# Attention stage: the place of the shared bank's products in TensorE's order

### What is the reference?

```python
xn = layernorm(x)
# attention, 16 heads of 128
q, k, v = (xn @ W.T for W in (Wq, Wk, Wv))            # per head
q = layer_norm(q * gamma + beta) * 128 ** -0.5
k = layer_norm(k * gamma + beta)
attn = where(causal, einsum('bqhd,bkhd->bhqk', q, k) ** 2, 0)
o = einsum('bhqk,bkhd->bqhd', attn, v) / (sum(attn, -1) + 1e-5)
attention = o @ Wo.T
# feed-forward, 8192 hidden
ffn = fwht(silu(xn @ W1.T) * (xn @ W3.T)) @ W2.T
out = x + attention + ffn
```

### What was edited?

Two things. A cm or vt product had as its earliest slot the one after the end of the group that completes its ych tile. It now has the second after it, and for y = 1 the third. The var products, placed relative to the cm products, move along; z products keep their slots. Within a slot, the product on bank_t now stands behind the value product where it had stood ahead of it. The two other engines walk the same plan, so their reads of bank_t move to the new slots too.

```diff
--- before.py
+++ after.py
@@ -73,7 +73,7 @@
 def plan_st():
 
     ends = {key: t[1] for key, t in HALF.items()}
-    todo = sorted((ends[(s, P_OF_Y[y])] + 1, s, y) for s in range(NS) for y in range(4))
+    todo = sorted((ends[(s, P_OF_Y[y])] + (3 if y == 1 else 2), s, y) for s in range(NS) for y in range(4))
     at = {last_step(h, tc) + 2 + A0: ("z", h, tc) for h in range(NHEAD) for tc in range(4)}
     used = set(at)
     for t, s, y in todo:
@@ -633,10 +633,10 @@
                 turn_x(t - 1)
             if 0 <= g < NSTEP:
                 score(g)
+            if 0 <= g - 3 < NSTEP:
+                value(g - 3)
             if t in ST:
                 shared(ST[t])
-            if 0 <= g - 3 < NSTEP:
-                value(g - 3)
             for s, p, d in GROUPS.get(t, ()):
                 products(s, p, d)
         pe_g.seen["last"] = pe_g.n
```

### Where does the old version spend its time?

One profiled execution on the slowest core, in us unless ns is written; L12 is line 12 of the kernel. 1 busy time (PEld: TensorE's weight loads), 2 busy tenths in 40 slices (PEclk: granted clock), 3 DMA queues, 4 the chain that ended last, 5 costly groups with the idle time before them and its releaser, 6 DMA issues.

```text
span 4109.6 us, 56715 instructions; the slowest of 8 cores (4084.3 to 4109.6 us)
## 1 busy us (share of the span) xinstructions
PE 3627.0 (88%) x17088; PEld 1631.9 (40%) x17088; DVE 1982.2 (48%) x3806; ACT 1218.5 (30%) x2178; POOL 178.6 (4%) x332
## 2 busy tenths in 40 slices
PE   1578888888886899999999999999995999999998
PEld 1233333333332344444444444444442444444444
DVE  4446556555655566666666666666660212011211
ACT  3345555555556222222222232222220000000000
POOL 0000000000000000000000000000000001000000
PEclk9799999999999999999999999999997999999999
DMA  5112122112211655555555555555548858995664
GB/s 155 39 24 39 29 37 45 32 30 39 39 31 33 121 116 124 124 128 134 134 134 116 124 116 122 126 131 134 134 108 279 279 207 278 270 291 209 241 220 149
DMA packets 209795, 526.07 MB, mean 128 GB/s; under 512 B 13408, under 2 KB 142432, under 8 KB 181344
## 3 DMA queue, kind: packets, MB, share of 16 engines
q0 software_dynamic: 45184, 167.79, 22.2%
q1 hardware_dynamic: 154816, 295.72, 21.9%
q10 hardware_dynamic: 9504, 58.92, 4.4%
HBM read 507.71 MB, written 148.90 MB: 160 GB/s over the span
## 4 chain that ended last, share of the span: by engine, by line
PE 70%; DVE 12%; issue 7%; DMA 7%; ACT 3%; DVEq 0%; ACTq 0%; SPq 0%; POOL 0%; POOLq 0%
PE ps_o L749 23%; PE ps_b L653 13%; PE ps_c L653 7%; PE ps_a L653 6%; PE bank_b L507 5%; PE bank_a L507 4%; DMA w_scr<-w2xy 4%; PE bank_c L507 3%; PE bank_o L626 3%; DVE us L1017 2%; PE bank_s L603 2%; DMA ust<-us_scr 2%; PE ps_h L676 1%; PE bank_t L584 1%; DVE hid L1014 1%
## 5 line engine op out<-in xcount | busy, mean ns | idle before, releaser
L749 PE MATMUL ps_o<-w2st,ust 128*128 128x512 f16 x4224 | 916.3, 380 | 41.4 <-DMA ust<-us_scr 41.4
L749 PEld LDWEIGHTS ps_o<-w2st,ust 128*128 128x128 bf16 x4224 | 414.0, 98 | 543.0 <-issue 47.2
L1154 ACT ACTIVATE attn<-bank_s,rk 128x512 bf16<-128x512 f32 (+3 forms) x640 | 396.8, 622 | 388.7 <-PE bank_s L603 246.1
L653 PE MATMUL ps_a<-x,wa 128*128 128x512 f16 x2048 | 486.6, 381 | 24.1 <-DMA wb<-w 24.1
L795 DVE SCALAR_TENSOR_TENSOR cacc<-ps_o,cacc 128x512 f32<-128x512 f32 x192 | 125.3, 687 | 690.4 <-PE ps_o L749 690.2
L927 DVE TENSOR_TENSOR zs<-zs,attn 128x512 bf16<-128x512 bf16 (+3 forms) x640 | 244.6, 382 | 143.2 <-ACT attn L1154 78.7
L653 PEld LDWEIGHTS ps_a<-x,wa 128*128 128x128 f16 x2048 | 198.3, 98 | 263.3 <-issue 31.2
L1290 ACT ACTIVATE w2xy<-ps_h 128x512 f16<-128x512 f32 x256 | 151.5, 599 | 314.5 <-PE ps_h L676 193.2
L653 PE MATMUL ps_b<-s2x,tw 128*128 128x512 f16 x1024 | 242.3, 379 | 0.0
L653 PE MATMUL ps_b<-x,wb 128*128 128x512 f16 x1024 | 242.0, 379 | 0.0
L653 PE MATMUL ps_c<-s1x,tw 128*128 128x512 f16 x1024 | 241.9, 379 | 0.0
(11 more groups left out here) (115 smaller groups left out, 4084.7 us busy)
## 6 DMA issues: line engine op xcount, KB each, us to landing
ust<-us_scr SPq DMA_DIRECT2D x112, 1024.0 KB, 12.2
us_scr<-us SPq DMA_DIRECT2D x64, 896.0 KB, 6.8
w2st<-w_scr ACTq DMA_DIRECT2D x56, 1024.0 KB, 11.2
w_scr<-w2t SPq DMA_DIRECT2D x64, 640.0 KB, 4.5
wa<-w POOLq DMA_DIRECT2D x64, 512.0 KB, 11.8
wb<-w POOLq DMA_DIRECT2D x64, 512.0 KB, 15.7
w2in<-w2p POOLq DMA_DIRECT2D x64, 512.0 KB, 6.5
ust<-so_scr SPq DMA_DIRECT2D x28, 1024.0 KB, 8.2
```

Source lines behind the costliest of these rows:

```text
L653: mm = e.matmul(bank[:], lhs[:, dc * 128:(dc + 1) * 128], xop(x, dc, c), start=(start and dc == 0), stop=(stop and dc == 7), skip_group_ch ...
L749: m = e.matmul(ps_o[tt][:], ust[wr][:, o:o + 128], rhs[:, j * 512:(j + 1) * 512], start=(kb == 0 and j == 0), stop=(kb == KB - 1 and j == 7))
L1154: e.activation(attn[g % 5][:, off:512], bank_s[g % 2][:, off:512], AF.Square, scale=rk[h % 2][:, j:j + 1]).then_inc(ac_g.h, ac_g.up(("sq", ...
```

### How fast was the old version?

| | |
|---|---|
| time, median of 3 runs | 4107.45 us (4102.59 to 4747.91) |
| profiled execution | 4111.16 us |
| its span, slowest core | 4109.6 us (cores 4084.3 to 4109.6) |
| TensorE matmuls | 3627.0 us busy, 88% |
| VectorE, ScalarE | 1982.2 us (48%), 1218.5 us (30%) |
| share of TensorE in the chain that ended last | 70% |
| VectorE in that chain | 12% |

### What happened to the run time?

The edit saved 4.4% of the run time.

The changed kernel takes 3925.2 us (median of 4 runs, 3923.34 to 4085.99) against 4105.47 us for the kernel before (median of 4 runs): a ratio of 0.956, 95% interval 0.9542 to 0.9577, which is 180 us less. Some executions are disturbed and up to some 600 us longer; the ratios leave them out, and the medians, which count them, would be at most some 2 us lower without them.

The account below looks back on a forecast made before the run. TensorE was taken to set the second stage's pace, though not at its peak, idling before products on bank_t. The sum was 4107 - 178 + 40 = 3969; predicted 3968 us, range 3910 to 4030.

Parts of the forecast that it names:

- TensorE sets the stage's pace: Second stage: TensorE busy 165 to 170 us of each window of about 205, idle nearly all before products on bank_t.
- a wait costs more than its row says: TensorE's ych waits: each costs some 0.15 us beyond its idle row, over 129 waits about 20 us.
- some 178 us of ych waits and restarts would go: Products on bank_t: later slots remove nearly all of 157.8 us of ych waits plus 20 us of extra cost.
- the value product, now ahead in the slot, gives a tile another 0.2 us: Inside a slot: the value product of 0.2 us ahead of the bank_t product gives the ych tile more time.
- shorter slots would bring 40 us of waits back: Second stage: with windows of 172 us instead of 206, waits on y2k, masks and squares grow by 40 us in all.
- the wait might only be handed on to squares, masks and bank_t's readers: Helper engines had used the pauses to catch up: only some 40 us gained, end 4067, within 2%; chance 0.08.

### Why was the prediction right, and which term was off?

The main cause: TensorE executes in order and stood still ahead of most products on the shared bank_t that read a freshly made ych tile, the sum or copy that ScalarE or VectorE makes of a projection group (129 waits in 192 such products). With the change it does other work in that time. Waits for ych fell from 157.8 us in 129 waits to 2.4 us in 9. Two one-sided kernels show it. With the later slots alone and the old order inside a slot the kernel took 3948.45 us, ych waits 4.0 us; with the old slots but the product put behind the slot's half group it took 3941.02 us. Both give most of the 180 us, by different means that have only the longer distance in common.

- That TensorE sets the stage's pace and that nearly all its idle time stands before products on bank_t: right. The last score product of the stage starts 180.4 us earlier, of the 187.8 us by which the two profiled spans differ.
- That a wait costs more than its row says, by about 0.15 us: borne out. Waits on bank_t fell by 159.3 us and TensorE's busy time by 24.7 us with the same instructions, 184 us together, against 187.8 us between the two profiled spans and 180 between the medians. There are 129 fewer waits on bank_t (223 and 94), so the busy time is 0.19 us for each. A matmul with another right behind it is followed after 0.22 us, but its busy time is counted as 0.38 us. The difference shows as busy time only where the engine then stands still.
- That some 178 us of ych waits and restarts would go: right in size; 2.4 us are left. One slot of about 1.3 us and a score cover the 1.14 us in which a tile was ready behind its group's end. For y = 1, the tile behind two operations of VectorE in a row, a v tile was ready after 1.80 us and a q or k tile after 1.93 us. With y = 1 in the second slot instead of the third, 11.9 us of ych waits came back, all but one of these waits on q and k tiles of VectorE, and the kernel took 3946.47 us.
- That the value product, now ahead in the slot, gives a tile another 0.2 us: borne out. The order alone gave 4066.87 us, 39 us of the 180, with each of the 129 ych waits 0.18 us shorter. What the prediction did not have is that it shortens the other waits on bank_t too. With the slots already later it adds 23 us (3948.45 to 3925.2), by waits on y2k (the squares of a k tile), zs (the running sum of the attention weights) and bank_t's readers rather than on ych.
- That shorter slots would bring 40 us of waits back, so that the sum was 3969: this is the mis-sized term, and it is why 3968 was 43 us too high while the range held the time. The waits on bank_t that are not for ych were 53.1 us (210.9 - 157.8) and became 49.2, 4 us less instead of 40 more; the scores' wait for squares went from 5.5 to 5.9. VectorE's and ScalarE's shares of a window did rise to 0.64 to 0.70, as estimated. But what I took from it, that other waits would then grow by 40 us, held only in part. With the later slots and the old order they grew by 15 us, from 53.1 to 68.1. The order works against it: alone, it took them down to 38.6 us. Both together leave 49.2 us. Within these the wait on zs doubled, 4.6 to 9.4 us, and that on y2k fell by 12 us, 15.8 to 3.7 (10.0 with the later slots alone, 7.7 with the order alone).
- That the wait might only be handed on to squares, masks and bank_t's readers, with the end at 4067: it didn't happen, apart from the 15 us just named. ScalarE's own idle time ahead of the squares fell from 388.7 to 244.3 us, and TensorE hardly waited more for them (5.9 us after 5.5), so ScalarE had not needed most of the pauses.

### What carries over to other kernels?

In a stage where one engine executes in order and sets the pace, measure from the trace how long after its source a tile is ready (here, in single tiles, 1.14 us, and 1.80 to 1.93 us where two operations follow each other), and put its reader at least so much of the pacing engine's own work behind. Which work lies between hardly matters: a later slot, and a place behind the slot's largest block, ended within 8 us of each other (3948.45 and 3941.02 us). Before fearing that the helper engines fall behind, take their busy share after the gain: at 0.64 to 0.70 of the window, with each score waiting only for the squares of two steps earlier, 15 us of 154 came back as other waits with the later slots alone (ych waits 157.8 to 4.0 us, the others 53.1 to 68.1), and none with the new order as well.

### What did the runs show that was not expected?

- With the slots of the kernel before and every product on bank_t last in its slot, var (the variance of k) and z (the row sums) too, 20.2 us of waits on bank_t not for ych were left, against 49.2 us in the changed kernel. The time that the readers of a one-buffer bank get may be worth as much thought as the time of its sources; that this is the reason is not shown. No kernel joined this with the later slots, so what both give together was not tried.
- TensorE's busy time isn't a constant of the work: the same instructions were 3627.0 us busy before and 3602.3 us after.
- The waits for v tiles and for q and k tiles differ. With y = 1 in the second slot, q and k tiles made by VectorE had 32 waits and v tiles none. Each of VectorE's two operations takes 0.69 us for a v tile and 0.75 us for one of q or k; whether that is the whole cause is not shown.
